# Self attention: low halves moved from GpSimd to VectorE, value projection moved behind the transposed maxima, first step begun with query half 1

## The edit

Low halves: `low` goes from GpSimd's list to VectorE's, for the queries of g + 2 at the end of kt 1 and for the keys at kt 7 ahead of the output's split. The normalisation is cut into `divide` and `split_output`, and the second division goes to kt 6. The value projection of the next pair is written to a bank of `ps_s[0]` instead of `turn[0]`, and TensorE does it after the last `values` and the transposition; ScalarE copies the transposed maxima ahead of the values. At kt 0 TensorE and ScalarE take query half 1 first, and half 0 waits there for the copy of the values.

```diff
@@ -461,6 +461,9 @@
         def projected(j, i, c):
             return ps_s[c][:, half(i)] if j == 0 else turn[0]
 
+        def v_bank(c):
+            return turn[0] if c else ps_s[0][:, 0:HALF]
+
         def y_tiles(g, kt):
 
             if g < PAIRS or g >= G or g % PAIRS != 1:
@@ -474,9 +477,15 @@
                       turn[0][:, 0:D], turn[1][:, 0:D], ps_o[:, 0:D], ps_o[:, HALF:HALF + D]]
             return places[t]
 
-        def norm_at(g):
-
-            return (7, 7) if g >= PAIRS and g % PAIRS == 1 else (5, 7)
+        def order(kt):
+
+            return (1, 0) if kt == 0 else (0, 1)
+
+        def score_count(g, kt, c):
+            return 2 * NK * g + 2 * kt + order(kt).index(c) + 1
+
+        def late_norm(g):
+            return g >= PAIRS and g % PAIRS == 1
 
         @block.sync
         def _(sp):
@@ -544,20 +553,8 @@
 
         @block.gpsimd
         def _(pool):
-            def low(j, i):
-                pool.wait_ge(s_hi[i], j + 1)
-                pool.tensor_tensor(lo[:, j % 3, i, :], raw[:, i, :], hi[:, j % 3, i, :],
-                                   ALU.subtract).then_inc(s_lo[i], 1)
-
             pool.wait_ge(s_bo, 32)
-            for i in range(2):
-                low(0, i)
-            low(1, 1)
-            for g in range(-1, G):
-                if g >= 0 and g + 2 < G:
-                    low(g + 2, 1)
-                if g + 2 < G:
-                    low(g + 2, 0)
+            for g in range(G):
                 if 3 <= g % PAIRS < 5:
                     b, h = g // PAIRS, slice(g % PAIRS * 4 - 12, g % PAIRS * 4 - 8)
                     pool.wait_ge(s_x, 16 * (b + 1))
@@ -577,7 +574,7 @@
                 cols = slice(pair * P, (pair + 1) * P)
                 for q in range(4):
                     ks = slice((4 * c + q) * P, (4 * c + q + 1) * P)
-                    ins = split_product(pe, turn[0][:, q * P:(q + 1) * P], range(KD), xT, wv,
+                    ins = split_product(pe, v_bank(c)[:, q * P:(q + 1) * P], range(KD), xT, wv,
                                         lambda k, ks=ks: (slice(None), b, k, ks),
                                         lambda k: (slice(None), k, cols))
                 ins.then_inc(s_v, 1)
@@ -596,9 +593,12 @@
                 ins.then_inc(s_base, 1)
 
             def scores(g, kt, c, shifted=True):
-                before = 2 * NK * g + 2 * kt + c - 1
-                if before >= 1:
-                    pe.wait_ge(s_p, before)
+                if kt >= 1:
+                    pe.wait_ge(s_p, score_count(g, kt - 1, c))
+                elif c == 0:
+                    pe.wait_ge(s_v_r, 2 * g + 1)
+                elif g >= 1:
+                    pe.wait_ge(s_p, score_count(g - 1, NK - 1, c))
                 ks, s = slice(kt * P, (kt + 1) * P), g % 3
                 for n, (k, q) in enumerate(((hi, hi), (hi, lo), (lo, hi))):
                     for x in range(2):
@@ -614,7 +614,7 @@
                 ins.then_inc(s_st, 1)
 
             def values(g, kt, c):
-                pe.wait_ge(s_p, 2 * NK * g + 2 * kt + c + 1)
+                pe.wait_ge(s_p, score_count(g, kt, c))
                 if kt == 0 and g >= 1:
                     pe.wait_ge(s_oev, 2 * (g - 1) + c + 1)
                 if kt == 0:
@@ -664,7 +664,6 @@
                             if g == -1:
                                 pe.wait_ge(s_kq_r[1], 4)
                             else:
-                                pe.wait_ge(s_v_r, 2 * g + 1)
                                 pe.wait_ge(s_mt_r, g + 1)
                         else:
                             maxima_free(j, kt - 1, 2)
@@ -683,11 +682,11 @@
                         if kt == 0:
                             pe.wait_ge(s_lo[0], g + 1)
                             pe.wait_ge(s_lo[1], g + 1)
-                        for c in range(2):
+                        for c in order(kt):
                             scores(g, kt, c, shifted=(kt > 0))
                         if kt == 0:
                             pe.wait_ge(s_line, 32 * (g + 1))
-                            for c in range(2):
+                            for c in order(kt):
                                 shift(c)
                     if j < G:
                         bases(j, kt)
@@ -711,12 +710,14 @@
                         if t == 0:
                             pe.wait_ge(s_ot, 2 * PAIRS * (b + 1))
                         output(b, t, range(KM), True, True).then_inc(s_y, 1)
+                    if last[0] >= 0:
+                        values(*last, 1)
                     if kt == V_FIRST and j < G:
-                        project_v(j, 0)
                         maxima_free(j, kt, 2)
                         pe.transpose(turn[1][0:2 * TT, 0:P], mx[:, j % 2, :], ident[:, :]).then_inc(s_mt, 1)
-                    if last[0] >= 0:
-                        values(*last, 1)
+                        if g >= 0:
+                            pe.wait_ge(s_p, score_count(g, kt, 0))
+                        project_v(j, 0)
             for c in range(2):
                 values(G - 1, NK - 1, c)
             totals(G - 1)
@@ -744,8 +745,8 @@
 
             def evacuate_v(j, c):
                 act.wait_ge(s_v, 2 * j + c + 1)
-                act.activation(v_pair[:, 4 * c:4 * c + 4, :], turn[0].rearrange("p (a b) -> p a b", b=P), ACT.Copy,
-                               scale=1.0 / WS).then_inc(s_v_r, 1)
+                act.activation(v_pair[:, 4 * c:4 * c + 4, :], v_bank(c).rearrange("p (a b) -> p a b", b=P),
+                               ACT.Copy, scale=1.0 / WS).then_inc(s_v_r, 1)
 
             def high(j, i):
                 act.wait_ge(s_rot[i], j + 1)
@@ -760,7 +761,7 @@
                 act.activation(m_rows[:], turn[1][0:2 * TT, 0:P], ACT.Copy, scale=-1.0 / MS).then_inc(s_mt_r, 1)
 
             def exponentials(g, kt, c):
-                act.wait_ge(s_st, 2 * NK * g + 2 * kt + c + 1)
+                act.wait_ge(s_st, score_count(g, kt, c))
                 if NK * g + kt >= 2:
                     gp, kp = (g, kt - 2) if kt >= 2 else (g - 1, kt + NK - 2)
                     act.wait_ge(s_pv, 2 * NK * gp + 2 * kp + c + 1)
@@ -811,8 +812,8 @@
                         evacuate_sums(g - 1)
                         evacuate_o(g - 1, 1)
                     if kt == V_FIRST and j < G:
+                        row(j)
                         evacuate_v(j, 0)
-                        row(j)
             for c in range(2):
                 evacuate_o(G - 1, c)
             evacuate_sums(G - 1)
@@ -831,6 +832,11 @@
                     dve.wait_ge(s_rot[0], j + 1)
                     dve.tensor_tensor(kd[:, j % 2, :], raw[:, 0, HALF:N], raw[:, 0, 0:HALF],
                                       ALU.subtract).then_inc(s_kd, 1)
+
+            def low(j, i):
+                dve.wait_ge(s_hi[i], j + 1)
+                dve.tensor_tensor(lo[:, j % 3, i, :], raw[:, i, :], hi[:, j % 3, i, :],
+                                  ALU.subtract).then_inc(s_lo[i], 1)
 
             def maxima(j, t):
                 dve.wait_ge(s_base, TT * j + t + 1)
@@ -855,11 +861,14 @@
                 dve.wait_ge(s_few, 64 * (g + 1))
                 dve.reciprocal(few[:], few[:]).then_inc(s_rec, 1)
 
-            def normalise(g, c):
+            def divide(g, c):
+                cs = half(c)
+                dve.wait_ge(s_inv, 64 * (g + 1))
+                dve.wait_ge(s_oev, 2 * g + c + 1)
+                dve.tensor_tensor(o_pair[:, cs], o_pair[:, cs], inv[:, cs], ALU.mult).then_inc(s_div, 1)
+
+            def split_output(g, c):
                 n, cs = 2 * g + c + 1, half(c)
-                dve.wait_ge(s_inv, 64 * (g + 1))
-                dve.wait_ge(s_oev, n)
-                dve.tensor_tensor(o_pair[:, cs], o_pair[:, cs], inv[:, cs], ALU.mult).then_inc(s_div, 1)
                 dve.wait_ge(s_div, n)
                 dve.tensor_copy(o_hi[:, g % PAIRS, cs], o_pair[:, cs]).then_inc(s_ohi, 1)
                 dve.wait_ge(s_ohi, n)
@@ -880,6 +889,8 @@
             for i in range(2):
                 multiply(0, i)
                 rotated(0, i)
+            for i in range(2):
+                low(0, i)
             multiply(1, 1)
             rotated(1, 1)
             for g in range(-1, G):
@@ -893,6 +904,8 @@
                     if kt == 0 and g >= 0 and g + 2 < G:
                         multiply(g + 2, 1)
                         rotated(g + 2, 1)
+                    if kt == 1 and g + 2 < G:
+                        low(g + 2, 1)
                     if kt == 1 and g >= 1:
                         reciprocals(g - 1)
                     if kt == 2 and g + 2 < G:
@@ -903,13 +916,23 @@
                         if t == 0:
                             dve.wait_ge(s_xb, 2 * (b + 1))
                         residual(b, t)
-                    if g >= 1:
-                        for c in range(2):
-                            if norm_at(g)[c] == kt:
-                                normalise(g - 1, c)
```

(16 more changed lines are left out.)

## The program it belongs to

```python
attn_in = _adaln(x, cond, ln1_w, ln1_b, g1_w, g1_b, b1_w, b1_b)
q = _heads(xq @ wq)
k, v = jnp.split(ctx @ wkv, 2, axis=-1)
q = _rope(q, sq, cq)
k = _rope(k, sk, ck)
sim = jnp.einsum('bhnd,bhmd->bhnm', q, k) * DH ** (-0.5)
a = jax.nn.softmax(sim, axis=-1)
o = jnp.einsum('bhnm,bhmd->bhnd', a, v)
x = o.reshape(...) @ wo + bo + x
```

## Where the time went without the edit

| | |
|---|---|
| time, median of 3 runs | 2573.34 us (2567.92 to 2577.14) |
| profiled execution | 2572.29 us, its span 2570.5 us |
| busy share of TensorE (PE), VectorE (DVE), ScalarE (ACT), GpSimd (POOL) | 88%, 74%, 52%, 20% |
| self attention, about 160 to 1600 us: PE busy in 100 us | 93.9 us in most stretches, 97.2 us in those with the output projection |
| the same: VectorE busy in 100 us | 88 to 90 us, 73 us in those with the output projection |
| granted TensorE clock there | 0.97 to 1.00 of full |
| GpSimd low halves, line 549 | 64 of 2409 ns, 154.2 us in all |
| VectorE operation on 128x1024, line 824 | 64 of 1220 ns |
| PE idle ahead of the shift matmuls, line 612, behind the DMA of `m_line` | 20.7 us in all |

### One profiled run, no edit

The page is one execution under the profiler, slowest core; times in us unless marked ns, Lnnn a source line. Parts: engine busy times, 40 slices in busy tenths (PEclk is TensorE's granted clock), DMA queues, the critical chain, the costliest instruction groups (busy, mean ns, idle before and its releaser), DMA issues. The chain is left out here.

```text
span 2570.5 us, 40008 instructions
## 1 busy us (share of the span) xinstructions
PE 2253.4 (88%) x15036; PEld 1044.1 (41%) x15036; DVE 1914.6 (74%) x2862; ACT 1332.4 (52%) x1655; POOL 510.4 (20%) x263
## 2 busy tenths in 40 slices
PE   2489999999989999999999999973699999994799
PEld 2133333334323335333334333343356565654566
DVE  6468988986988996888897888757575757575553
ACT  5256666664656664666664566625352535343321
POOL 3101111110120110111100011003354545461100
PEclk7689999999999999999999999995899999997899
DMA  4101001001100101110010100023332223233110
GB/s 157 52 25 43 34 26 42 34 34 34 59 34 26 42 34 42 51 34 34 34 34 34 59 34 34 10 79 102 100 95 86 82 84 96 82 98 124 50 50 33
DMA packets 106254, 143.81 MB, mean 56 GB/s; under 512 B 28209, under 2 KB 74367, under 8 KB 106111
## 3 DMA queue, kind: packets, MB, share of 16 engines
q1 hardware_dynamic: 106111, 141.87, 17.3%
HBM read 55.70 MB, written 12.85 MB: 27 GB/s over the span
## 5 line engine op out<-in xcount | busy, mean ns | idle before, releaser
L625 PE MATMUL sa_ps_o<-sa_probs,sa_v_pair 128*64 128x512 f32 x2048 | 550.3, 623 | 54.7 <-DVE sa_mx L839 54.7
L768 ACT ACTIVATE sa_probs<-sa_ps_s 128x1024 f32<-128x1024 f32 x512 | 498.7, 1026 | 63.6 <-PE sa_ps_s L612 63.4
L852 DVE TENSOR_TENSOR sa_acc<-sa_acc,sa_probs 128x1024 f32<-128x1024 f32 x384 | 509.8, 1369 | 7.8 <-ACT sa_probs L768 7.8
L839 DVE CUSTOM_DVE_ANT_0 sa_rise<-sa_ps_t,sa_rise 128x512 f32<-128x512 f32 x512 | 332.8, 687 | 233.9 <-PE sa_ps_t L594 233.9
L756 ACT ACTIVATE sa_rise<-sa_ps_t 128x1024 f32<-128x1024 f32 x256 | 261.8, 1023 | 346.1 <-PE sa_ps_t L587 346.1
L549 POOL TENSOR_TENSOR sa_lo<-sa_raw,sa_hi 128x1024 f16<-128x1024 f32 x64 | 154.2, 2409 | 1366.0 <-ACT sa_hi L752 1366.0
L625 PEld LDWEIGHTS sa_ps_o<-sa_probs,sa_v_pair 128*64 128x64 f32 x2048 | 102.5, 135 | 287.3 <-issue 177.8
L612 PE MATMUL sa_ps_s<-sa_m_line,sa_m_ones 64*128 64x512 f16 x1024 | 193.0, 383 | 20.7 <-DMA sa_m_line<-sa_m_rows 20.7
L605 PE MATMUL sa_ps_s<-sa_hi 64*128 64x512 f16 x1024 | 199.2, 385 | 0.0
L605 PE MATMUL sa_ps_s<-sa_lo,sa_hi 64*128 64x512 f16 x1024 | 198.9, 384 | 0.0
L605 PE MATMUL sa_ps_s<-sa_hi,sa_lo 64*128 64x512 f16 x1024 | 198.8, 384 | 0.0
(11 more groups left out here) (259 smaller groups left out, 4515.3 us busy)
## 6 DMA issues: line engine op xcount, KB each, us to landing
sa_swp<-sa_raw SPq DMA_DIRECT2D x128, 256.0 KB, 2.4
ca_swp<-ca_raw SPq DMA_DIRECT2D x70, 256.0 KB, 2.4
sa_inv<-sa_scratch SPq DMA_DIRECT2D x128, 128.0 KB, 2.9
ca_q_hl<-ca_hi SPq DMA_DIRECT2D x68, 128.0 KB, 2.3
ca_q_hl<-ca_lo SPq DMA_DIRECT2D x68, 128.0 KB, 2.3
sap_xs<-in_x SPq DMA_DIRECT2D x4, 1024.0 KB, 7.2
sa_xr<-in_x SPq DMA_DIRECT2D x4, 1024.0 KB, 5.9
cap_xs<-x_after_self SPq DMA_DIRECT2D x4, 1024.0 KB, 7.3
```

The lines of the kernel that those rows point to most:

```text
L625: ins = pe.matmul(ps_o[rows(x), half(c)], v_pair[:, kt, rows(x)], probs[:, kt % 2, c, half(x)], start=(kt == 0), stop=(kt == NK - 1))
L768: act.activation(probs[:, kt % 2, c, :], ps_s[c][:, :], ACT.Exp, scale=float(DH) ** -0.5).then_inc(s_p, 1)
L839: dve.tensor_tensor_reduce(out=rise[:, half(x)], in0=turn[x], in1=rise[:, half(x)], scale=1.0, scalar=-3.0e38, op0=ALU.add, op1=ALU.max, a ...
L852: dve.tensor_tensor(acc[:, c, :], before, probs[:, kt % 2, c, :], ALU.add).then_inc(s_acc[c], 1)
```

## Timing with the edit

New time over old: 0.9682, so faster.

The kernel after took 2492.25 us (median of 4 runs, 2488.9 to 2493.67), the kernel before, run beside it, 2574.70 us (2567.92 to 2577.14): ratio 0.9682, 95% interval 0.9664 to 0.9699, so 82 us less. The forecast was 2524 us with a range of 2503 to 2550 us.

What follows compares the result with a forecast made beforehand. TensorE, busy for 94 of 100 us, was taken to bound self attention, so only idle time could be won. The terms 34 + 5 + 15 - 5, about 49 us, gave 2524 us, range 2503 to 2550 us.

Steps and rivals of the forecast that it cites:

- What bounds the stage: Through self attention: TensorE, busy for 94 of 100 us, bounds the kernel, so only its idle time can be won.
- The gap at kt 6: At kt 6: without GpSimd's low half VectorE's adds of kt 5 return to 2.35 us, closing TensorE's 1.32 us gap.
- The step that failed: At kt 6: about 26 ordinary pairs at 1.32 us give 34 us; output projection pairs add 5 us.
- The line of maxima: At kt 0: transposition and copy of the maxima come about 0.6 us earlier, worth 0.5 us times 30, 15 us.
- What it costs: VectorE's low halves, 1.22 us each, cost about 5 us together in three late-normalising pairs and the preparation.
- The rival named: At kt 2 and kt 7: adds stay at 4.29 us, maxima come 1.2 us later, 2600 us; chance of slower 0.04.

## Review

### Why the prediction was wrong in size

The direction was right, the size was not: 49 us were forecast, 82 us measured, and the time fell below the range. The terms, point by point.

**What bounds the stage.** TensorE was said to bound self attention, so only its idle time could be won. The first half holds: in the kernel after, of the seven stretches of 100 us between 160 and 1260 us without the output projection, six are full of its work and the seventh has 98.7 us. The conclusion drawn from it does not: a busy share of 94% hides at which clock the engine is busy.

**The gap at kt 6, and the main cause.** It was said that GpSimd's low half lengthens VectorE's adds of kt 5, and that the gap closes once GpSimd is quiet. That is right, and it is the main cause of the outcome. With the low halves on VectorE as the only change, the kernel took 2514.2 us, 62 us of the 82. With the whole change made and GpSimd given an operation of the same size at the old places, whose result nobody uses, it took 2593.3 us, 101 us more than the kernel after: VectorE's two adds take 4.5 us again instead of 2.35 us, and the gaps are back.

The Trainium skill's page "SBUF — State Buffer", section "Who interferes with whom", has a rule for it: a VectorE instruction with two inputs in SBUF contends with a GpSimd instruction that reads SBUF, one with at most one such input (outside the two-port modes) does not. The traces agree on both sides: the adds went from 2.35 to 4.29 us, the maxima, with one operand in PSUM, kept their 0.69 us beside a bias add.

**The step that failed.** The gaps at kt 6 were counted as 26 of 1.32 us, 34 us, and the rest of the 54.7 us was put to the pairs with the output projection, with 5 us of it won. In fact 17 gaps were of 1.32 us, and 8 of 3.48 us stood in the pairs where GpSimd adds the bias right behind its low half and stretches VectorE's division from 0.68 to 2.84 us as well. All closed: 52 us instead of 39. One pair had been read and taken for all; the 25 waits there between 200 and 1600 us are 50.4 us in all and so 2.0 us each, which would already have told that some were much longer.

**The term that was missing.** The sum had nothing for the clock. At each gap of 3.48 us the granted clock fell to 0.50 (1.2 of 2.4 GHz). TensorE was busy for 40.5 us in these eight stretches, against 12.8 us in the three of the kernel after, and half the difference, about 14 us by this estimate, is won besides. That the gaps set the clock was shown in the kernel before itself: with only its eight bias adds moved ahead of the second low half, no gap of 3.48 us was left, the clock stayed at 1.00 through the whole stage, and the time fell to 2542.9 us, by 34 us, while the idle time at the values fell by 13 us only. Not every long gap does it: that kernel and the kernel before each have one of 2.41 us without a fall. The two terms together, 13 us of idle time and 14 us of clock, are most of the 33 us by which the forecast fell short.

By the Trainium skill's page "TensorE: Matmul & The Clock Gate", section "What's actually happening", a clock gate with these two levels follows the engine's recent activity. The traces agree: it fell at idle stretches of TensorE, under the same work that runs at full clock elsewhere.

**The line of maxima.** Half a microsecond a pair, 15 us, was forecast from bringing the transposition and its copy forward. The idle time went from 20.7 to 1.3 us, 19 us (30 of the 31 waits had been 0.6 to 0.8 us, and only the one read closely 1.54 us), and the turn from kt 7 to kt 0 is 0.15 us shorter besides (5.84 to 5.69 us from one difference product to the next), about 5 us in 31 pairs. Alone, this part took the kernel to 2549.7 us, 27 us less than the kernel beside it. With query half 1 first, no idle time of TensorE is marked behind the copy of the values.

**What it costs.** 5 us were forecast for VectorE's added work, of 1.22 us each; the price of one is exact (mean 1219 ns), and kt 1, 6 and 7 of ordinary pairs have room for it, as forecast. The bill is 15 us of new idle time instead. In the three pairs that normalise late, the gap at the next kt 0 grew from 0.2 to 2.2 us (6 us). And GpSimd, without low halves to hold it, now makes both bias adds in a row beside VectorE's adds of kt 7, which take 5.70 us: three gaps of about 3.1 us, each with a stretch at half clock behind it. That collision was not foreseen. With the bias adds held back to a moment where VectorE stands, these gaps were gone and the kernel took 2474.9 us, 17 us less than the kernel after; in the traces its self attention is 12 us shorter.

**The sum.** 52 + 19 + 5 - 15 + 14 is 75 us, of the 81 us between the two profiled spans. What is left is the run-out and restart of TensorE around each closed gap, which its idle marks don't hold: at an ordinary kt 6 the step is shorter by 1.54 us for a mark of 1.32 us, 5 us in 25 pairs, and at kt 0 TensorE is busy for 0.06 us less a pair, 2 us in all. That last part is worked out from the traces, not tested alone.

**The rival named.** That the long adds were not GpSimd's doing was given as the strongest way to a slower kernel, at 2600 us. It did not hold: the adds went back to 2.35 us. The run with GpSimd kept at work beside them, 2593.3 us, shows about the price that it would have had.

### What to carry to other kernels

An engine that is busy for a fifth of the time can set the pace of one that is never its partner: look up what it runs beside, and compare the same operation's duration with and without it, before its load is judged by the page. Where idle times of one group add up, look at how they are spread (total, times, longest) before one of them is multiplied, and read the granted clock of the stretch behind the longest: here eight such gaps, 28 us, cost an estimated 20 us more by the clock. When an engine's list is emptied, ask when the rest of it will now start, and what it then lies beside.

### What the runs showed of the hardware

- Two VectorE adds of 128x1024 f32 took 2.35 us alone, 4.29 to 4.52 us beside one whole GpSimd operation of that size, 5.70 us beside two in a row. The multiplication of 128x512 in `divide` took 0.68 us alone and 2.84 us beside a bias add.
- GpSimd pays as well: its bias add took 2.36 us where VectorE stood (in the kernel with the adds held back), and 3.32 to 3.35 us where it began while VectorE's adds ran. The first of two in a row began ahead of the adds of kt 7 and took 2.36 us though they ran beside it (kernel after, 643.07 us).
- The half clock came with 8 of 8 gaps of 3.48 us in the kernel before, 7 of 8 in the one with the value projection alone, and 8 of 8 of 3.7 us in the one with GpSimd kept at work; with all three of 3.0 to 3.2 us in the kernel after; with all three of 2.6 us in the one with the low halves alone, and the one of 2.64 us with GpSimd kept at work; with one of three single gaps of 2.41 us (with the value projection alone, but not in the kernel before nor in the one with the earlier bias add); of three gaps of 2.2 us, with none in the kernel after, one with GpSimd kept at work and two with the bias adds held back; and, from 150 us to the stage's end, with no gap of 1.9 us or less in any of the seven traces.
